# First attention of an eight-core transformer kernel: value products by batch on alternating column halves, and quantized weights turned behind the last tile

## The edit

The value products are made for one batch at a time: eight for each tile, each with 64 columns of c_t as weights, 34 columns moved, and the sums written to the batch's own 64 partitions, so that batch 0 and batch 1 alternate between the two column halves of the array. The sums of both batches then have the same layout, and ScalarE squares and copies them with one instruction each instead of two. The turning of the quantized weights and the product that spreads the scale of the down weights move from the block `l0_ffn_weights` to the end of TensorE's work in the first attention, and the four copies out of PSUM move from VectorE to ScalarE, between its root of the third quarter's rows and the root of the last quarter's heads. A small memset goes from that block into the first quarter of GpSimd's work. The turned weights lie in a buffer that the parts of the gates used before.

```diff
@@ -288,6 +288,9 @@
                     pool.wait_ge(sm.row_stats, 2 * (k + 1))
                     row_variance(pool, rows_step, m, quarter(k))
                     pool.sem_inc(sm.variance, 1)
+                if k == 0:
+                    pool.wait_ge(sm.rows_in, 32)
+                    rows_step.link(pool.memset(m.dn_t[96:P, 2, :], 0.0))
 
         @block.vector
         def _(dve):
@@ -489,6 +492,8 @@
                     step.link(dve.tensor_scalar(raw, raw, MAGIC + QMAX, MAGIC - QMAX - 1, ALU.min, ALU.max))
                 if at in (4, 7):
                     step.link(dve.tensor_scalar(raw, raw, MAGIC, None, ALU.subtract))
+                if at == 7:
+                    dve.tensor_scalar(m.dn_diag, m.ident[:, :], m.dn_scale[:, 0:1], None, ALU.mult).then_inc(sm.whole_weights, 1)
 
             for n in range(TILES):
                 weigh(n)
@@ -608,9 +613,11 @@
                 pe.wait_ge(sm.values, 2 * (n // QT) + 2)
                 reach(pe, sm.sums_out, n - 1)
 
-                tile = m.values[:, NH0 * (n % (2 * QT)):NH0 * (n % (2 * QT) + 1), :, :].rearrange("p (c k) r w -> p k c (r w)", c=2)
+                tile = m.values[:, NH0 * (n % (2 * QT)):NH0 * (n % (2 * QT) + 1), :, :].rearrange("p (c k) r w -> p c k (r w)", c=2)
                 for k in range(MASKS):
-                    ins = pe.matmul(banks[6 + n % 2][:, 4 * W * k:4 * W * (k + 1)], m.c_t[n % 2][:, P * k:P * (k + 1)], tile[:, k], start=True, stop=True)
+                    for c in range(2):
+                        ins = pe.matmul(banks[6 + n % 2][S * c:S * (c + 1), 2 * W * k:2 * W * (k + 1)], m.c_t[n % 2][:, P * k + S * c:P * k + S * (c + 1)],
+                                        tile[:, c, k], start=True, stop=True)
                 ins.then_inc(sm.av_done, 1)
 
             pe.wait_ge(sm.q_out, GROUPS)
@@ -630,6 +637,15 @@
                     decay(n + AHEAD)
                 values(n)
 
+            pe.wait_ge(sm.whole_weights, 1)
+            pe.wait_ge(sm.exped, TILES)
+            pe.matmul(banks[4][:, 0:P], m.ones[:, :], m.dn_diag, start=True, stop=True)
+            for k in range(6):
+                pe.transpose(m.wide[0][:, k * P:(k + 1) * P], m.gu_raw[:, k, :], m.ident[:, :])
+            for k, n in enumerate(CHUNKS):
+                ins = pe.transpose(banks[2][0:n, k * P:(k + 1) * P], m.dn_raw[:, 0, k * P:k * P + n], m.ident[:, :])
+            ins.then_inc(sm.turned_weights, 1)
+
         @block.scalar
         def _(act):
             act.dma_start(m.tanh_g[:, 0:2], m.g_xattn.partition_broadcast(P)).then_inc(m.scales_loaded, 16)
@@ -694,12 +710,9 @@
                 act.wait_ge(sm.av_done, n + 1)
                 reach(act, sm.hidden, k - 1)
                 reach(act, sm.x_added, k - 1)
-                for c in range(2):
-                    half = slice(S * c, S * (c + 1))
-                    sums = banks[6 + n % 2][half, 0:2 * NH0 * W].rearrange("p (k c r w) -> p c r k w", c=2, r=2, w=W)[:, c]
-                    act.activation(m.hsq[k % 2][half, i].rearrange("p (r k) d -> p r k d", r=2), sums[:, :, :, 0:DH0], ACT.Square)
-                    ins = act.copy(m.num[k % 2][half, i].rearrange("p (r k) w -> p r k w", r=2), sums)
-                ins.then_inc(sm.sums_out, 1)
+                sums = banks[6 + n % 2][:, 0:NH0 * W].rearrange("p (k r w) -> p r k w", r=2, w=W)
+                act.activation(m.hsq[k % 2][:, i].rearrange("p (r k) d -> p r k d", r=2), sums[:, :, :, 0:DH0], ACT.Square)
+                act.copy(m.num[k % 2][:, i].rearrange("p (r k) w -> p r k w", r=2), sums).then_inc(sm.sums_out, 1)
 
             def head_root(k):
                 act.wait_ge(sm.head_var, k + 1)
@@ -726,6 +739,11 @@
                 if k > 1 and 3 <= at < 7:
                     rows_out(k - 2, range(2 * (at - 3), 2 * (at - 2)))
             row_root(2 * QUARTERS - 2, quarter(QUARTERS - 2))
+            act.wait_ge(sm.turned_weights, 1)
+            act.copy(m.gu_t, m.wide[0][:, 0:6 * P].rearrange("p (k n) -> p k n", k=6))
+            act.copy(m.dn_t[:, 0:2, :], banks[2][:, 0:2 * P].rearrange("p (k n) -> p k n", k=2))
+            act.copy(m.dn_t[0:96, 2, :], banks[2][0:96, 2 * P:3 * P])
+            act.copy(m.dn_row, banks[4][:, 0:P])
             head_root(QUARTERS - 1)
             rows_out(QUARTERS - 2, range(QT))
             row_root(2 * QUARTERS - 1, quarter(QUARTERS - 1))
@@ -763,13 +781,7 @@
 
         @block.vector
         def _(dve):
-            dve.tensor_scalar(m.dn_diag[:, :], m.ident[:, :], m.dn_scale[:, 0:1], None, ALU.mult).then_inc(sm.quantized, 1)
             scale_and_inverse(dve, m, scale, m.x_top[:, :], 0, top_row)
-            dve.wait_ge(sm.turned, 1)
-            dve.tensor_copy(m.gu_t[:, :, :], m.wide[0][:, 0:6 * P].rearrange("p (k n) -> p k n", k=6))
-            dve.tensor_copy(m.dn_t[:, 0:2, :], m.ps[2][:, 0:2 * P].rearrange("p (k n) -> p k n", k=2))
-            dve.tensor_copy(m.dn_t[0:96, 2, :], m.ps[2][0:96, 2 * P:3 * P])
-            dve.tensor_copy(m.dn_row[:, :], m.ps[3][:, 0:P])
             dve.wait_ge(scale.spread, 1)
             dve.tensor_copy(m.x_scale[:, :], pair_spread)
 
@@ -781,7 +793,6 @@
         @block.gpsimd
         def _(pool):
             step = Chain(pool, sm.pool)
-            step.link(pool.memset(m.dn_t[96:P, 2, :], 0.0))
             step.link(pool.memset(m.pos_v[:, :, :], 0.0))
             pool.sem_inc(sm.zeroed, 1)
             step.link(pool.memset(m.v_block[:, :, :, :, :, :], 0.0))
@@ -792,13 +803,6 @@
         def _(pe):
             pe.wait_ge(scale.col, 1)
             pe.transpose(top_row, m.top_col[:, :], m.ident[:, :]).then_inc(scale.row, 1)
-            pe.wait_ge(sm.quantized, 1)
-            pe.matmul(m.ps[3][:, 0:P], m.ones[:, :], m.dn_diag[:, :], start=True, stop=True)
-            for k in range(6):
-                pe.transpose(m.wide[0][:, k * P:(k + 1) * P], m.gu_raw[:, k, :], m.ident[:, :])
-            for k, n in enumerate(CHUNKS):
-                ins = pe.transpose(m.ps[2][0:n, k * P:(k + 1) * P], m.dn_raw[:, 0, k * P:k * P + n], m.ident[:, :])
-            ins.then_inc(sm.turned, 1)
             pe.wait_ge(scale.pair, 1)
             pe.matmul(pair_spread, m.ones[0:1, :], m.top_pair[:, :], start=True, stop=True).then_inc(scale.spread, 1)
 
@@ -1818,8 +1822,12 @@
         m.out_tiles = out.rearrange("(i c) s f -> (c s) i f", c=2)
         m.dn_raw_t = sb("dn_raw", [P, 1, 352])
         m.gu_raw, m.dn_raw = m.gu_raw_t[:, :, :], m.dn_raw_t[:, :, :]
-
-        m.fw = sems("ffn0_w", "pool", "zeroed", "quantized", "turned")
+        m.kept = sb("kept", [P, 12 * P], BF16)
+        m.gu_t = m.kept[:, 0:6 * P].rearrange("p (k n) -> p k n", k=6)
+        m.dn_t = m.kept[:, 6 * P:9 * P].rearrange("p (k n) -> p k n", k=3)
+        m.dn_row = m.kept[:, 9 * P:11 * P].bitcast(F32)
+
+        m.fw = sems("ffn0_w", "pool", "zeroed")
         scale_sems = [sems(f"scale{k}", "dve", "col", "row", "pair", "spread") for k in range(2)]
         m.fu = counted("ffn0_up", "scaled", "shifted", "middle", "turned", "quantized", "upped", "stood", "silu", "up_out", "product", "topped",
                        "cleared", "hidden")
...
@@ -1852,7 +1860,8 @@
-                m.g_parts, m.gmax_parts = (sl(k, [P, 3, 2, P], BF16) for k in ("g_parts", "gmax_parts"))
+                m.g_parts, m.gmax_parts = (m.kept[:, 6 * P * k:6 * P * (k + 1)].rearrange("p (q r y) -> p q r y", q=3, r=2) for k in range(2))
+                m.dn_diag = m.g_nat[:, 0, 0, :]
@@ -1900,10 +1909,6 @@
-                m.dn_diag = sl("dn_diag", [P, P])
-                m.dn_row = sl("dn_row", [P, E])
-                m.gu_t = sl("gu_t", [P, 6, P], BF16)
-                m.dn_t = sl("dn_t", [P, 3, E], BF16)
@@ -1946,13 +1951,13 @@
-            m.route_x = [sl(f"stage_x2{k}", [P, GROUP, E]) for k in range(2)]
+            m.route_x = [sl("stage_x20", [P, GROUP, E])]
-            m.wsum, m.weight_t = sl("wsum", [P, OWN]), sl("weight_t", [EXPERTS, 512])
+            m.wsum, m.weight_t = sl("wsum", [P, OWN]), m.proj_raw[0:EXPERTS, :, :].rearrange("p k f -> p (k f)")
```

More of the change, by code:

```diff
@@ L1060, in vector @@
         dve.wait_ge(sm.scale_out, 1)
-        step.link(dve.tensor_scalar(m.dn_row[:, :], m.dn_row[:, :], m.h_scale[:, 0:1], m.tanh_g[:, 2:3], ALU.mult, ALU.mult))
-        scale = m.dn_row[:, :].unsqueeze(1).to_broadcast([P, HT, E])
+        step.link(dve.tensor_scalar(m.dn_row, m.dn_row, m.h_scale[:, 0:1], m.tanh_g[:, 2:3], ALU.mult, ALU.mult))
+        scale = m.dn_row.unsqueeze(1).to_broadcast([P, HT, E])
         for u in range(HALVES):
@@ L1840, in build @@
                             "rows_in", "row_max", "exp_max", "scored", "decayed", "exped", "weighed", "av_done", "sums_out", "head_var",
-                            "head_root", "hidden", "scaled", "x_added", "pool", "row_stats", "normal", "x_normed", x_in=4, c_in=4, ct_in=4)
+                            "head_root", "hidden", "scaled", "x_added", "pool", "row_stats", "normal", "x_normed", "whole_weights", "turned_weights", x_in=4, c_in=4, ct_in=4)
```

## The computation

```
# first attention, reshaped to sequences of the reference's batches
D = exp(log_D - max_log_D)                       # causal decay by gates
C = (q k^T / sqrt(dh)) * D
h = (C / (max(|C.sum|, exp(-max_log_D)) + eps)) v
x = x + tanh(g) * layernorm_per_head(h) * out_w
# first feed-forward
def weight_fake_quant(w):
    scale = max|w| over a row / 127
    return clip(round(w / scale), -128, 127) * scale
xq = act_fake_quant(layernorm(x))                # one scale for all of x
h = act_fake_quant(silu(xq @ wq_gate.T) * (xq @ wq_up.T))
x = x + tanh(g) * (h @ wq_down.T)
```

## The kernel as it stood

| | us |
|---|---|
| median of 3 runs (lowest, highest) | 319.84 (318.38, 324.87) |
| the profiled execution | 322.15 |
| its span, slowest core (8 cores) | 319.4 (313.7 to 319.4) |
| TensorE matmul busy in the span | 235.4 |
| VectorE busy | 224.4 |
| ScalarE busy | 179.6 |
| GpSimd busy | 112.0 |
| mean granted clock, both dies | 0.867 and 0.869 |

### Its profile

How to read it: one execution, slowest core, us unless ns; L and a number is a source line. 1 busy time by engine, 2 the same in 40 slices (tenths; PEclk the granted TensorE clock), 3 DMA queues, 4 the chain that set the end, 5 groups by cost and what they waited for, 6 DMA issues and landing times. The chain is left out here.

```text
span 319.2 us, 5116 instructions; the slowest of 8 cores (313.7 to 319.4 us)
## 1 busy us (share of the span) xinstructions
PE 235.4 (74%) x1712; PEld 187.2 (59%) x1712; DVE 224.4 (70%) x545; ACT 179.6 (56%) x397; POOL 112.0 (35%) x152
## 2 busy tenths in 40 slices
PE   0498894379999999301576526889998279999996
PEld 0498892268888887201322103548798147888875
DVE  5599877957678678688379996673661353878772
ACT  1228792047777998642499728645362116875750
POOL 9783031400355752741675310076900000011311
PEclk9999999869999999655599955895899575999999
DMA  3989880400000000000489515300001200530001
GB/s 92 289 213 157 117 265 3 97 8 0 0 2 0 3 0 1 2 0 13 71 232 306 35 29 71 46 2 2 0 2 37 35 1 1 164 105 0 0 0 33
DMA packets 40661, 19.44 MB, mean 61 GB/s; under 512 B 28820, under 2 KB 37116, under 8 KB 40332
## 3 DMA queue, kind: packets, MB, share of 16 engines
q1 hardware_dynamic: 40156, 18.99, 27.2%
q10 hardware_dynamic: 480, 0.13, 0.2%
HBM read 17.99 MB, written 1.13 MB: 60 GB/s over the span
## 5 line engine op out<-in xcount | busy, mean ns | idle before, releaser
L613 PEld LDWEIGHTS banks<-values,c_t 128*128 128x128 f32 x256 | 33.8, 193 | 6.3 <-DVE c_t L419 1.9
L597 PE MATMUL banks<-q_masked,k_pad 128*128 128x256 f32 x128 | 36.7, 414 | 0.0
L1577 POOL TENSOR_TENSOR KT<-KT,stage_xt 128x512 f32<-128x512 f32 x6 | 7.8, 1293 | 74.7 <-DVE stage_xt L1606 74.7
L613 PE MATMUL banks<-values,c_t 128*128 128x68 f32 x256 | 32.7, 270 | 1.1 <-DVE c_t L419 1.0
L419 DVE TENSOR_TENSOR c_t<-banks,decay 128x512 f32<-128x512 f32 x32 | 22.1, 691 | 13.7 <-ACT decay L690 6.0
L1655 ACT ACTIVATE W_raw<-banks,b_cols 128x512 f32<-128x512 f32 x32 | 21.1, 684 | 10.5 <-PE banks L1677 9.5
L690 ACT ACTIVATE decay<-banks 128x512 f32<-128x512 f32 x32 | 18.9, 595 | 13.4 <-PE banks L604 13.1
L254 POOL TENSOR_TENSOR values<-C,value_mean 64x1024 f32<-64x1024 f32 x8 | 15.5, 1936 | 28.7 <-DVE value_mean L324 28.0
L597 PEld LDWEIGHTS banks<-q_masked,k_pad 128*128 128x128 f32 x128 | 23.7, 205 | 2.6 <-issue 0.3
L568 PE MATMUL banks<-gate_w,C 128*128 128x16 f32 x64 | 14.3, 372 | 12.0 <-DMA C<-in_ctx_t_dram 12.0
L568 PEld LDWEIGHTS banks<-gate_w,C 128*128 128x128 f32 x64 | 14.2, 332 | 12.0 <-issue 12.0
(11 more groups left out here) (336 smaller groups left out, 647.5 us busy)
## 6 DMA issues: line engine op xcount, KB each, us to landing
X<-in_x_dram SPq DMA_DIRECT2D x4, 512.0 KB, 9.1
C<-in_ctx_t_dram SPq DMA_DIRECT2D x4, 512.0 KB, 9.9
k_pad<-in_ctx_t_dram SPq DMA_DIRECT2D x4, 512.0 KB, 10.3
C<-in_ctx_v_dram SPq DMA_DIRECT2D x4, 512.0 KB, 9.0
W_raw<-in_W_dram SPq DMA_DIRECT2D x1, 2048.0 KB, 10.2
C<-weight_dram SPq DMA_DIRECT2D x2, 1024.0 KB, 7.6
pos_right<-pos_dram SPq DMA_DIRECT2D x12, 64.0 KB
CT<-in_ctx_t_dram SPq DMA_DIRECT2D x1, 256.0 KB, 2.9
```

Source lines behind the costliest of these rows:

```text
L597: ins = pe.matmul(banks[n % SCORE_BANKS].rearrange("p (k c s) -> p k c s", k=MASKS, c=2)[:, :, c, :], m.k_pad[:, 2 * n + c].rearrange("p r ...
L613: ins = pe.matmul(banks[6 + n % 2][:, 4 * W * k:4 * W * (k + 1)], m.c_t[n % 2][:, P * k:P * (k + 1)], tile[:, k], start=True, stop=True)
```

## Forecast, written ahead of the run

The prediction took TensorE to set the pace in the tile loop. Its terms, 6.5 (products) + 0.7 (ScalarE's late copies) + 1.0 (weights block) = 8.2 us from 319.84, gave about 311.6 us, range 308.5 to 316.5.

## On the chip

Faster: a run takes 2.4% less time than it did.

| | before | after |
|---|---|---|
| median us (lowest, highest) | 319.51 (318.38, 324.87), 4 runs | 312.08 (311.44, 312.75), 4 runs |
| ratio to before, 95% interval | | 0.9762 (0.9727 to 0.9798) |
| the profiled execution, us | 322.15 | 312.75 |
| its span, slowest core | 319.4 (core 5) | 309.7 (core 1) |
| loop, first to last value product, mean of 8 cores | 62.12 | 57.07 |

The kernel became 2.4% faster, 7.4 us by the medians. The stretches above (all means of 8 cores) give 5.05 + 0.33 + 0.21 + 1.46 = 7.05 us of it; the first part of the feed-forward behind them takes what it took.

A forecast was written before the change was run, and what follows sets the result against it.

The forecast's parts named there:

- argued from a later stage of the same kernel: Tile loop: a later stage alternating column halves takes 35 ns a pair with 18 columns, so 35 to 42 ns with 34.
- The step that failed: Tile loop: sixteen value pairs take 0.56 to 0.67 us, 0.17 to 0.28 less a tile, 5.4 to 9.0 over 32; counted 6.5.
- off the path except at the end: ScalarE loses two of four instructions a tile; only the last normalizers' 1.25 us wait for its late copies matters; counted 0.7 us.
- held back for its uneven work: Tile loop: VectorE, busy 9.69 us in 12, may eat some of the products' gain in quarters 1 to 3; counted 6.5 us.
- 1.0 was forecast: Weights block: VectorE loses four copies, but SyncE issues loads until 153.61 and the next block starts at 154.87; about 1 us goes.
- gave back little: End of first attention: new weight copies ahead of the last heads' root may give back half the tail's gain; counted 0.7 us.

## Looking back

### Why the prediction came out right, and which terms in it were not

The prediction named 311.6 us and a range of 308.5 to 316.5; the kernel took 312.08. The sum was right, but its terms missed in opposite directions, so that it came within 0.5 us is in part luck. By the ratios of runs with a part of the change put back, the 7.6 us (0.0238 x 319.5) divide into 1.7 us for the moved weights (old products, moved weights: ratio 0.9946), 3.0 us for the new products (new products and moved weights, but ScalarE's copies in four pieces: 0.9851), and 2.8 us for the joined copies (all of it: 0.9762). The forecast had 1.0, 6.5 and 0.7. The intervals of the ratios, about 0.3%, leave the first part uncertain by about 1 us and each of the others by about 1.5. Products and copies together, 5.9 us, were forecast at 7.2. How they share it depends on the order too: the joined copies were measured with the new products in place, whose shorter step is what makes late copies dearer.

**Main cause of the gain: TensorE paces the loop, and its step fell.** It was busy without a break but for one stalled step and the last tiles, and its step fell from 1.98 to 1.87 us, about 3.1 us over the loop. The one stalled step of 2.70 us is gone with the joined copies, which gives 0.7 us more, and the last two tiles, which no longer wait for late exponentials, give 1.2 us, so that the loop fell from 62.1 to 57.1 us. That the gain of the products comes from loading one column half while the other multiplies was argued from a later stage of the same kernel, and it holds: with the products ordered so that they do not alternate, the same sixteen pairs took 0.85 us a tile, in place of 0.59, and the step 2.12 us in place of 1.87 (that kernel took 323.82 us, and 7 us of its slowest core's time are steps at the lower clock, as the last section shows). The Trainium skill, page "TensorEngine Tiling (Array Packing)", section "Key Properties", says that different tiles can load weights and multiply in parallel; the two orders show it here, 53 ns a pair against 33 to 37. The Trainium skill, page "TensorE: Matmul & The Clock Gate", section "The mechanism", says that a load overlaps a running product only when the row group differs, beside loads into the background weight buffer, which it lets go ahead. Here all pairs use all 128 rows and differ in column half alone, and the order of the halves alone took them from 53 ns to 37, so the measurement decides.

**The step that failed: the products' gain was taken whole from their own duration.** 0.17 to 0.28 us a tile were forecast for sixteen pairs at 35 to 42 ns. The pairs themselves did better, 0.25 us less with 37 ns each. But the step fell by only 0.11 us, where 6.5 us over 32 tiles asked for 0.20, since the change between full-width and half-width products costs time that no row of the value products holds: 0.09 us at the decay product, whose end the first half-width load waits for (0.31 us from start to start in place of 0.22), and 0.05 us at the scores. With two tiles' value products made back to back, so that the width changed half as often, the step fell to 1.71 us. So one change and back costs up to 0.32 us, 0.26 of it from the width alone, and 0.12 us of that lie inside the products' own 0.59 us (two tiles' products back to back took 1.06 us, so the second tile's added 0.47). The Trainium skill, page "TensorEngine Tiling (Array Packing)", section "Key Properties", says that changing the tiling mode, not just the tile, drains TensorE; the traces agree and put 0.26 to 0.32 us on it here. The trace of the kernel before already had a possible sign, in the load row of its 64-column stage, which follows full-width products:

```profile
235.40 1.01 PEld L1424 LDWEIGHTS banks<-v_block,C 128*64 128x64 f32 x32 [0.16 <-issue]
```

The stage was used for its pace of 33 to 35 ns a pair; the 0.16 us without a load just before it, on entering half width, was not read.

**ScalarE was put down as off the path except at the end, for 0.7 us; it was worth 2.8 us.** With its copies left in four pieces, and all else changed, the kernel took 315.05 us. Between 108 and 120 us ScalarE was busy for 11.09 of 12 us. A tile in which it also writes normalized rows takes it 2.29 us, from exponential to exponential, against a step of 1.98 before and 1.87 after; VectorE waited for exponentials, lost its lead, and TensorE then waited 1.2 us for c_t. In the kernel before, the same chain had cost one step of 2.70 us. The forecast read ScalarE's busy share from the stretch 96 to 108 us (9.69 of 12) and not from the next, where it was 11.65 on the same core (the fourth busy time in the row):

```profile
108.00:120.00 12.00, 12.00 (x82) 10.66 (x81) 8.76 (x20) 11.65 (x40) 8.33 (x12) 1.00 0.01 1
```

**VectorE did not eat the gain.** The forecast held back for its uneven work, with 9.69 us in 12. At a step of 1.87 us it was busy for 9.9 to 10.0 of 12 from 84 us on (core 1), and TensorE never waited for it between the second tile and the last two. At 1.71 us, with two tiles' products back to back, TensorE did wait, once for 1.28 us.

**The weights block gave 1.7 us, by the traces and by the ratio, where 1.0 was forecast.** The step was right: after the change SyncE's loads end the block. Before, it took 5.05 us on every core, up to VectorE's last copies. On core 5, from which the forecast was made, one load took SyncE 1.56 us to issue:

```profile
149.62 0.28 DVE L766 TENSOR_SCALAR dn_diag<-ident,dn_scale 128x128 f32<-128x128 f32 x1 [0.54 <-PEq L144]
...
149.82 0.15 DVE L738 TENSOR_REDUCE top_col<-x_top 128x1 f32<-128x5 f32 x1
...
150.45 1.56 SPq L760 DMA_DIRECT2D proj_raw<-in_Wv_dram  x1
...
154.44 0.15 DVE L774 COPY x_scale<-banks 128x2 f32<-128x2 f32 x1
```

That is not a fixed cost: after the change it took 0.42 us on seven of eight cores. So the stretch from VectorE's reduction to the feed-forward takes 3.4 to 3.5 us on those, and 4.5 us on the core where the issue took 1.55 us. There the gain was 0.5 us, so that the 1.0 us read from such a core was too much for it and too little for the others. Another 0.2 us came from the step at 149.62, which stood ahead of the reduction and left the block with the weights. The new copies on ScalarE gave back little: the heads' variance is done at 130.34 us and their root starts at 130.61, 0.27 us later, where it had been 0.09 us later before.

### What to carry to other kernels

Small products whose output is half as wide as the array can be loaded and multiplied at 33 to 37 ns a pair when they alternate column halves, and at 53 ns when they do not; the order alone was worth 0.26 us a tile, more than the 0.11 us by which the whole change shortened the step. Price a change of product shape by the step from tile to tile, with the neighbours, not by the product's own rows: going to half width and back cost 0.26 to 0.32 us each time, so group what has the same width, as far as the engines that feed it keep up (here they did not: grouping by two tiles took 0.16 us off the step, and the kernel took 311.84 us, as without it). And when the pace-setter is made faster, look at the stretch where each helper is busiest, not at an average one: two instructions saved on an engine "off the path" brought nearly as much as the products did.

### What the runs showed of the hardware that was not expected

With the order of the value products turned so that they do not alternate, the slowest core (core 5) made its first four steps at 3.88 us in place of 2.12, although the window prints a granted clock of 1.00. The window of core 5:

```profile
72.00:84.00 12.00, 12.00 (x68) 8.41 (x67) 4.28 (x10) 3.22 (x10) 0.00 (x0) 1.00 0.00 0
```

In the same window core 1 of the same run made 124 products, not 68. That 1.00 on core 5 is not from a record. The first clock record in its trace starts at 83.57 us, and the window counts a stretch without a record as 1.00. Core 6 of the same run has a record from 60.40 to 74.06 us, and it is 0.50, the lower of TensorE's two levels (1.2 GHz):

```profile
68.00:74.00 6.00, 6.00 (x39) 4.07 (x37) 1.16 (x2) 1.64 (x4) 0.00 (x0) 0.50 0.00 0
```

The timeline of TensorE on core 6 in this stretch:

```profile
68.75 1.52 PE L619 MATMUL banks<-values,c_t 128*64 128x34 f32 x16
70.20 2.07 PE L602 MATMUL banks<-q_masked,k_pad 128*128 128x256 f32 x4
72.06 0.63 PE L609 MATMUL banks<-decay_r,decay_l 112*128 112x512 bf16 x1
72.62 1.52 PE L619 MATMUL banks<-values,c_t 128*64 128x34 f32 x16
```

The timeline of TensorE on core 5, where there is no clock record:

```profile
74.70 1.52 PE L619 MATMUL banks<-values,c_t 128*64 128x34 f32 x16
76.16 2.07 PE L602 MATMUL banks<-q_masked,k_pad 128*128 128x256 f32 x4
78.02 0.63 PE L609 MATMUL banks<-decay_r,decay_l 112*128 112x512 bf16 x1
78.58 1.52 PE L619 MATMUL banks<-values,c_t 128*64 128x34 f32 x16
```

The times are the same, so core 5 ran at the lower level too, until about 83.6 us. Each such step costs 1.76 us more; four of them make 7.0 us, which is how much longer its loop is (71.5 us) than that of the undisturbed cores (64.0 to 64.7). Every kernel here comes to its first value products at the lower level or just out of it; a few microseconds before, TensorE had stood idle, waiting for a load (4.63 us on core 6, 5.68 us on core 5). On most cores the clock rises within the first step: that step took 1.98 to 3.09 us before the change and 1.87 to 3.24 us after it. Why it rose later on cores 0, 5 and 6 of the run without alternation stays open.

SyncE's issue of one load of this block took between 0.42 and 1.95 us from core to core before the change, and 0.42 us on seven of eight cores after it; why it varies was not tried.
